# Rotary pair exchange by DMA in the second attention, and a new order of the constants' loads

## The chip, the cores and the metric

The kernel runs on the 8 cores of one Trainium2 chip. Each core computes two of the sixteen sequences, and no data goes between cores. The metric is the device time in microseconds of the slowest core. Three executions before the change took 357.9, 358.66 and 380.54 us (median 358.66); the profiled one took 357.62 us.

## What is computed

One macaron block over x of shape (16, 256, 128): a half-weighted attention-and-experts layer, a retention layer, and the same half-weighted layer again, with the same weights. The rotation of queries and keys is the part that the change touches:

```
def _rope(x, theta):
    angles = jnp.arange(seq)[:, None] * theta
    cos, sin = jnp.cos(angles)[None, None], jnp.sin(angles)[None, None]
    x1, x2 = (x[..., 0::2], x[..., 1::2])
    return jnp.concatenate([x1 * cos - x2 * sin, x1 * sin + x2 * cos], axis=-1)
...
x = x + 0.5 * _L0_ffn_ref(_layernorm(x), ...)     # first attention, router, 31 experts
x = x + _L0_attn_ref(_layernorm(x), ...)          # retention
x = x + 0.5 * _L0_ffn_ref(_layernorm(x), ...)     # second attention, router, 31 experts
```

In `_L0_ffn_ref`: rms norm, q, k and v with biases, rotation, causal softmax attention with 16 heads of 64, output projection, then a shared and 31 routed experts with the top 3 gates.

## The kernel before

Every engine has its program written out by hand, in order, with semaphores between them. The layers are called FFN0, RET and FFN1. An attention has 16 units (`UNITS`): 2 sequences by 8 pairs of heads. A unit is one 128x512 tile: 128 partitions are two heads of 64 features, the first 256 columns are queries over the sequence and the last 256 are keys. The features of a rotary pair lie in neighbouring partitions, so the rotation needs each partition's neighbour: that is the exchange.

`attention(layer)` exists once for each engine and steps over u. In step u:

- PE: masks of unit u (L993), transposes of the normalised probabilities of unit u-3 (L1016), their product with the values of unit u-4 (L1029, L1030), scores of unit u (L1002), then `pair` (L941): the projections of unit u+3 into one PSUM bank. `made_beside(u)` gives that unit; unit 15 is made in step 13, with none in step 12, where the output projection of the first sequence stands (L972).
- VectorE (DVE): reciprocal of the sums of unit u-1 (L1486), the maxima of unit u (L1491, L1492), then `rotate` of unit u+3.
- ScalarE (ACT): copies, the four exponentials of unit u (L734), and for some units `biased` (L706, L707).
- GpSimd (POOL): the four normalisations of unit u-1 (L596), then `rotated` of unit u+3, the addition that ends its rotation (L553).

So POOL must do the addition of unit u+3 before the normalisations of unit u, and PE needs these in step u+3.

`rotate` has two forms. Units of `BY_ACT` and the first three have their projections and biases copied to SBUF by `biased`; then VectorE does a shuffle over partitions (L1476) and two 128x512 multiplies in SBUF with cos and sin (L1478, L1479). The other units are read by VectorE from PSUM: a shuffle (L1464), two 128x256 multiplies with cos from PSUM (L1466) and two with sin from SBUF (L1471). In FFN1 units 0, 1, 2, 4, 6, ... 14 take the first form and 3, 5, ... 15 the second.

At the start of FFN1 POOL runs `entered`: addition of unit 0, of unit 1, then `rsqrt` (L547) for the second sequence. VectorE rotates units 0 and 1, adds the retention's result (`retained`), takes the variance, rotates unit 2, waits for that `rsqrt` and normalises two tiles of z (L1415), which PE then transposes (L947). After unit 15's addition, POOL does the `rsqrt` of the first sequence's second norm and then the normalisations of units 13 and 14.

SyncE (SP) issues every DMA in one order and waits in that order: first weights, then pieces of the expert weights (`STREAM`), each as soon as its slot is free, then, after the first attention, the retention's weights.

Of the kernel before, what the change touches and what calls it, by code (L numbers as in the profile page):

```python
# [49 lines left out]
UNITS = CB * HP  # L50
# [13 lines left out]
QKS = 3  # L64
BY_ACT = {FFN0: (3, 4, 6, 8, 10), FFN1: tuple(range(4, UNITS, 2))}
# [125 lines left out]
def build(nc, x_in, ins, out):  # L191
    ctx = ExitStack()
    with ctx:
# [59 lines left out]
        qk_tile, swap_tile = e_tile[0:QKS], e_tile[QKS:QKS + 2]  # L253
# [99 lines left out]
        s_ready, s_mask = sem("s_ready"), sem("s_mask")  # L353
# [16 lines left out]
        qk_acc = signal("qk_acc", UNITS, RUNITS)  # L370
        reads = lambda layer, by: sum(by_act(layer, u) == by for u in range(RUNITS if layer == RET else UNITS))
        qk_read_act = Signal(sem("qk_read_act"), [reads(layer, True) for layer in range(3)])
        qk_read_dve = Signal(sem("qk_read_dve"), [reads(layer, False) for layer in range(3)])
        qk_swap, qk_mul, qk_rot = signal("qk_swap", UNITS, RUNITS), signal("qk_mul", UNITS, RUNITS), signal("qk_rot", UNITS, RUNITS)
# [25 lines left out]
        def qk_read(layer, u):  # L400

            by = by_act(layer, u)
            signal_ = qk_read_act if by else qk_read_dve
            return signal_.sem, signal_.at(layer, sum(by_act(layer, n) == by for n in range(u + 1)))

# [72 lines left out]
        late = ("ow", "decay", "rcos", "rsin", "rwo")  # L478
# [4 lines left out]
        def _(sp):  # L483
# [19 lines left out]
            for c, (n, a, b) in enumerate(STREAM):  # L503
# [18 lines left out]
        def _(pool):  # L522
# [412 lines left out]
        def _(pe):  # L935
# [109 lines left out]
            def attention(layer):  # L1045
                for u in range(UNITS + LAG):
# [194 lines left out]
            def retention():  # L1241
                pair(RET, RET_EARLY)
# [125 lines left out]
        def _(dve):  # L1368
# [81 lines left out]
            def rotate(layer, u):  # L1450

                tile, swapped = qk_tile[u % QKS], swap_tile[u % 2]
                if u >= 2:
# [5 lines left out]
                if not by_act(layer, u):  # L1459
# [8 lines left out]
                    last.then_inc(qk_read_dve.sem, 1)  # L1468
# [4 lines left out]
                    last.then_inc(qk_mul.sem, 1)  # L1473
                else:
# [3 lines left out]
                    dve.tensor_tensor(two(tile), two(tile), table(cosT), ALU.mult)  # L1478
# [353 lines left out]
```

## Time and profile before

| | us |
|---|---|
| median of three executions | 358.66 |
| the profiled execution | 357.62 |
| its span, slowest core (core 1) | 355.8 |
| its spans over the eight cores | 352.5 to 355.8 |
| second attention on core 1, about | 227 to 292 |
| busy over the span: PE | 326.4 (92%) |
| DVE | 291.7 (82%) |
| ACT | 263.0 (74%) |
| POOL | 189.0 (53%) |
| mean granted TensorE clock, core 1 and core 5 | 0.979 and 0.995 |

The profile's span runs from the first to the last instruction of one core; 1.8 us of the execution lie outside it. Busy time is a union over an engine's instructions. A matmul's end is modelled and matmuls overlap, so a busy PE is judged here by the spacing of starts. The granted clock is a share of full speed, 2.4 GHz.

### The profile page before, as it was taken

The page shows a single profiled execution, that of the slowest core. Times are in us where ns is not written, and L with a number is a line of the kernel's source. Part 1 is how long each engine was busy: PE and PEld are TensorE (multiplying, and loading weights), DVE is VectorE, ACT ScalarE, POOL GpSimd, SP SyncE. Part 2 cuts the span into 40 slices and gives each one's busy share as a digit, 9 for nine tenths or more (in the row PEclk, how much of TensorE's full clock was granted, in tenths as well). Part 3 has the DMA queues.
Part 4 walks back from the last instruction along what each step waited for, and adds up shares of the span by engine and source line. Part 5 has one row for each costly group of instructions (what it writes and reads, how often), then busy time and mean ns, then how long its engine had stood idle before and what let it go on. Part 6 is the DMA issues. An engine that isn't in the chain of part 4 may idle for free.

```text
span 355.8 us, 7744 instructions; the slowest of 8 cores (352.5 to 355.8 us)
## 1 busy us (share of the span) xinstructions
PE 326.4 (92%) x2656; PEld 283.5 (80%) x2656; DVE 291.7 (82%) x819; ACT 263.0 (74%) x738; POOL 189.0 (53%) x276
## 2 busy tenths in 40 slices
PE   8768889899999999999998899799999999999996
PEld 7556657688788898987888788577788878999995
DVE  4997997968487999898789658979995738799895
ACT  3857987868958787763655757588887785789893
POOL 2445897998373433031347753479999726211100
PEclk9988989999999999999999999899999999999999
DMA  6920661012600000000000000000000000000000
GB/s 147 240 80 26 197 193 31 0 32 62 199 2 0 3 1 2 0 4 0 2 0 2 2 2 0 2 1 2 3 0 3 2 0 2 1 2 3 15 3 15
DMA packets 8918, 11.37 MB, mean 32 GB/s; under 512 B 1456, under 2 KB 6448, under 8 KB 8752
## 3 DMA queue, kind: packets, MB, share of 16 engines
q1 hardware_dynamic: 8880, 10.88, 10.9%
q8 instruction: 21, 0.34, 0.4%
q14 instruction: 17, 0.14, 0.1%
HBM read 10.62 MB, written 0.26 MB: 31 GB/s over the span
## 4 chain that ended last, share of the span: by engine, by line
PE 48%; DVE 26%; POOL 14%; ACT 7%; issue 4%; DMA 1%; SPq 0%; DVEq 0%; POOLq 0%
POOL G L596 8%; PE scores L941 7%; PE bank L941 5%; PE bank L972 5%; PE bank L1157 5%; POOL E L553 4%; PE transposes L1157 4%; PE transposes L941 4%; PE scores L1148 4%; DVE gated L1609 4%; DVE V L1605 3%; PE transposes L1016 3%; PE scores L1002 3%; PE bank L1029 2%; DVE E L1476 2%
## 5 line engine op out<-in xcount | busy, mean ns | idle before, releaser
L596 POOL TENSOR_SCALAR G<-G,rinv 128x128 f32<-128x128 f32 (+1 forms) x128 | 66.0, 532 | 5.2 <-DVE rinv L1486 5.2
L553 POOL TENSOR_TENSOR E<-E 128x512 f32<-128x512 f32 x34 | 44.6, 1312 | 38.1 <-DVE E L1479 21.1
L1609 DVE TENSOR_TENSOR gated<-V,gated 128x256 fp32r<-128x256 f32 x128 | 61.3, 484 | 0.0
L734 ACT ACTIVATE G<-scores,negm 128x128 f32<-128x128 f32 (+1 forms) x128 | 52.1, 422 | 12.4 <-DVE negm L1492 12.0
L613 POOL TENSOR_SCALAR gated<-V 128x256 fp32r<-128x256 f32 x30 | 14.9, 498 | 74.4 <-DVE V L1605 71.2
L1605 DVE TENSOR_TENSOR V<-V,scores 128x256 f32<-128x256 f32 x124 | 51.0, 412 | 3.0 <-PE scores L1148 1.2
L824 ACT ACTIVATE gated<-V 128x256 fp32r<-128x256 f32 x98 | 40.4, 413 | 15.4 <-DVE V L1605 15.1
L809 ACT ACTIVATE V<-scores,c_cols 128x256 f32<-128x256 f32 x86 | 39.8, 470 | 7.6 <-PE scores L941 5.9
L1148 PE MATMUL scores<-gates,sel 128*128 128x256 f32 x124 | 37.9, 309 | 6.5 <-DVE V L1605 6.3
L1002 PE MATMUL scores<-E 64*128 64x128 f32 x384 | 31.3, 297 | 2.5 <-POOL E L553 2.5
L1157 PE MATMUL transposes<-gated,hi_rew 128*128 128x256 f32 x124 | 32.7, 285 | 0.0
L1148 PEld LDWEIGHTS scores<-gates,sel 128*128 128x128 f32 x124 | 23.1, 187 | 11.4 <-DVE V L1605 10.5
L1002 PEld LDWEIGHTS scores<-E 64*128 64x128 f32 x384 | 25.0, 195 | 8.7 <-issue 5.7
L1016 PE MATMUL transposes<-c_identf,G 128*128 128x128 f32 x192 | 27.4, 279 | 4.7 <-POOL G L596 4.4
L1157 PE MATMUL bank<-gated,hi_rew 128*128 128x256 f32 x124 | 31.6, 288 | 0.1
L718 ACT ACTIVATE PT<-transposes 128x768 f32<-128x768 f32 x32 | 26.2, 820 | 3.2 <-PE transposes L1016 3.2
L1016 PEld LDWEIGHTS transposes<-c_identf,G 128*128 128x128 f32 x192 | 21.3, 141 | 8.1 <-POOL G L596 6.9
L734 ACT ACTIVATION_READ_ACCUMULATOR G<-scores,negm 128x1 f32 x128 | 26.6, 207 | 0.0
L941 PE MATMUL scores<-actH,hi_rew 128*128 128x256 f32 x84 | 23.9, 284 | 0.0
L1157 PEld LDWEIGHTS bank<-gated,hi_rew 128*128 128x128 f32 x124 | 23.0, 189 | 0.9 <-DVE gated L1609 0.5
L941 PE MATMUL scores<-actH,lo_rew 128*128 128x256 f32 x84 | 23.6, 282 | 0.0
L1157 PEld LDWEIGHTS transposes<-gated,hi_rew 128*128 128x128 f32 x124 | 23.5, 189 | 0.0
(316 smaller groups left out, 1017.7 us busy)
## 6 DMA issues: line engine op xcount, KB each, us to landing
C<-in_rew SPq DMA_DIRECT2D x8, 256.0 KB, 6.2
E<-in_rew SPq DMA_DIRECT2D x4, 256.0 KB, 3.2
c_decay<-in_decay SPq DMA_DIRECT2D x1, 1024.0 KB, 7.3
G<-in_wv SPq DMA_DIRECT2D x2, 256.0 KB, 5.4
c_ow<-in_ow SPq DMA_DIRECT2D x1, 512.0 KB, 5.2
c_rwo<-in_rwo SPq DMA_DIRECT2D x1, 512.0 KB, 8.5
N<-in_rew SPq DMA_DIRECT2D x2, 256.0 KB, 2.7
E<-in_rwv SPq DMA_DIRECT2D x2, 256.0 KB, 4.8
```

The lines of the kernel that those rows point to most:

```text
L553: pool.tensor_tensor(dst, dst, swapped, ALU.add).then_inc(qk_rot.sem, 1)
L596: last = pool.tensor_scalar(w, w, rinv[:, n % NPB, q, h:h + 1], 1.0, ALU.mult, ALU.mult)
L734: last = act.activation(prob[:, u % NPB, h, a:b], S[u % 2][:, h, a:b], ACT.Exp, bias=negm[:, u % 2, q, h:h + 1], accum_out=rsum[:, u % NPB ...
L809: act.activation(hsb[e % NH], h_ps(e), ACT.Gelu, bias=col("shb1") if k == 0 else col("reb1", k - 1)).then_inc(h_out.sem, 1)
L824: act.activation(gated_hi(e), hsb[e % NH], ACT.Copy).then_inc(hi_out_act.sem, 1)
L941: last = pe.matmul(dst, w if tok is None else y, y if tok is None else w, start=k == 0, stop=k == 2)
L1002: last = pe.matmul(S[u % 2][:, h, at:at + P], qk[r, 0, q_at:q_at + P], qk[r, 1, k_at:k_at + P], start=False, stop=at == 2 * P)
L1016: last = pe.transpose(pt_ps[h][:, q * P:(q + 1) * P], w[:, q * P:(q + 1) * P], W["identf"][:, :])
L1148: pe.matmul(gate_ps(e), sel[:, k - 1:k].broadcast_to((PARTS * SLOT, P)), gT[:, batch[g]], start=True, stop=True).then_inc(gb_acc.sem, 1)
L1157: last = pe.matmul(y_ps[g], weights[n][:, at:at + P], h, start=(k, j) == (0, 0), stop=(k, j) == (EXPERTS, 2))
L1605: dve.tensor_tensor(hsb[e % NH], hsb[e % NH], gate_ps(e), ALU.mult).then_inc(hg_out.sem, 1)
L1609: dve.tensor_tensor(gated_lo(e), hsb[e % NH], gated_hi(e).bitcast(F32), ALU.subtract)\
```

## The change

In FFN1, units 1 to 15 lose their partition shuffle. VectorE writes the product with sin into a tile `turn` (one of two), SP sends its even partitions to the odd ones of `swap_tile` and its odd to the even ones, 64 partitions of 2 KB in each of two DMAs, and POOL subtracts the arrived tile where it added. Units 3 to 15 are now all read from PSUM by VectorE in four 128x256 multiplies; ScalarE's `biased` stays for units 0, 1 and 2 alone. The reader of a bank that PE waits for is now counted by `qk_cos`. FFN0 and RET keep their shuffles. The output weights `ow` (512 KB) are issued right behind the sixth expert piece with a semaphore of their own; `rcos`, `rsin`, `decay` and `rwo` (1.8 MB) are issued behind the retention's weights, and PE and VectorE wait for them at the retention's first use.

```diff
-BY_ACT = {FFN0: (3, 4, 6, 8, 10), FFN1: tuple(range(4, UNITS, 2))}
+DMA_FROM = {FFN0: UNITS, FFN1: 1}
+BY_ACT = {FFN0: (3, 4, 6, 8, 10), FFN1: ()}
...
+        def swap_pairs(engine, layer, u):
+
+            engine.wait_ge(qk_mul.sem, qk_mul.at(layer, u + 1))
+            if u >= 2:
+                engine.wait_ge(qk_rot.sem, qk_rot.at(layer, u - 1))
+            for odd in range(2):
+                engine.dma_start(swap_tile[u % 2][odd::2, :], turn_tile[u % 2][1 - odd::2, :]).then_inc(s_swapped[u % 2], 16)
...
-        late = ("ow", "decay", "rcos", "rsin", "rwo")
+        late = ("rcos", "rsin", "decay", "rwo")
...
-                if c == C_PIECES - 2:
-                    for m in late:
-                        sp.dma_start(W[m][:, :], ins[m]).then_inc(s_late, 16)
...
+            for c in range(SLOTS):
+                stream(c)
+            sp.dma_start(W["ow"][:, :], ins["ow"]).then_inc(s_ow, 16)
+            for c in range(SLOTS, len(STREAM)):
+                stream(c)
...
+            for m in late:
+                sp.dma_start(W[m][:, :], ins[m]).then_inc(s_late, 16)
+            for u in range(DMA_FROM[FFN1], UNITS):
+                swap_pairs(sp, FFN1, u)
...
             def rotated(layer, u):
 
                 dst, swapped = (rqk_tile[u], rswap_tile[u]) if layer == RET else (qk_tile[u % QKS], swap_tile[u % 2])
+                if by_dma(layer, u):
+                    pool.wait_ge(qk_cos.sem, qk_cos.at(layer, u + 1))
+                    pool.wait_ge(*swapped_by_dma(layer, u))
+                    pool.tensor_tensor(dst, dst, swapped, ALU.subtract).then_inc(qk_rot.sem, 1)
+                    return
...
-                            pe.wait_ge(s_late, 16 * len(late))
+                            pe.wait_ge(s_ow, 16)
...
             def retention():
+                pe.wait_ge(s_late, 16 * len(late))
...
+                if (u, i) == (0, 1):
+                    dve.wait_ge(s_late, 16 * len(late))
...
-                if u >= 2:
+                if u >= 2 and not by_dma(layer, u):
                     dve.wait_ge(qk_rot.sem, qk_rot.at(layer, u - 1))
...
+                turn = turn_tile[u % 2]
+                if by_dma(layer, u) and u >= 2 and by_dma(layer, u - 2):
+                    dve.wait_ge(*swapped_by_dma(layer, u - 2))
+                if not by_act(layer, u) and not by_dma(layer, u):
...
+                elif not by_act(layer, u):
...
+                    dve.wait_ge(qk_acc.sem, qk_acc.at(layer, u + 1))
+                    for dst, by in ((turn, sinT), (tile, cosT)):
+                        for c, bias in enumerate((qbh[:, hp:hp + 1], col("kb", hp))):
+                            last = dve.scalar_tensor_tensor(out=two(dst)[:, c, :], in0=ps[:, c, :], scalar=bias, in1=by[:, :],
+                                                            op0=ALU.add, op1=ALU.mult)
+                        last.then_inc((qk_mul if by is sinT else qk_cos).sem, 1)
+                elif by_dma(layer, u):
+                    dve.wait_ge(*qk_read(layer, u))
+                    dve.tensor_tensor(two(turn), two(tile), table(sinT), ALU.mult).then_inc(qk_mul.sem, 1)
+                    dve.tensor_tensor(two(tile), two(tile), table(cosT), ALU.mult).then_inc(qk_cos.sem, 1)
```

How the instructions move on VectorE, in two steps of the second attention. E is the tile of queries and keys (and of their exchange), CS the cos and sin tables, bank a PSUM bank. Before, the rotations of units 4 and 5 with the reciprocal and maxima between them:

```order
L1476 STREAM_SHUFFLE E<-E 128x512
L1478 TENSOR_TENSOR E<-E,CS 128x512
L1479 TENSOR_TENSOR E<-E,CS 128x512
L1486 RECIPROCAL rinv<-rsum 128x4
L1491 TENSOR_REDUCE negm<-scores 128x2
L1492 TENSOR_REDUCE negm<-scores 128x2
L1464 STREAM_SHUFFLE E<-bank 128x512
L1466 SCALAR_TENSOR_TENSOR E<-bank,qbh,CS 128x256
L1466 SCALAR_TENSOR_TENSOR E<-bank,c_cols,CS 128x256
L1471 SCALAR_TENSOR_TENSOR E<-E,qbh,CS 128x256
L1471 SCALAR_TENSOR_TENSOR E<-E,c_cols,CS 128x256
```

Now the same place:

```order
L1519 SCALAR_TENSOR_TENSOR E<-bank,qbh,CS 128x256
L1519 SCALAR_TENSOR_TENSOR E<-bank,c_cols,CS 128x256
L1519 SCALAR_TENSOR_TENSOR E<-bank,qbh,CS 128x256
L1519 SCALAR_TENSOR_TENSOR E<-bank,c_cols,CS 128x256
L1538 RECIPROCAL rinv<-rsum 128x4
L1543 TENSOR_REDUCE negm<-scores 128x2
L1544 TENSOR_REDUCE negm<-scores 128x2
L1519 SCALAR_TENSOR_TENSOR E<-bank,qbh,CS 128x256
L1519 SCALAR_TENSOR_TENSOR E<-bank,c_cols,CS 128x256
L1519 SCALAR_TENSOR_TENSOR E<-bank,qbh,CS 128x256
L1519 SCALAR_TENSOR_TENSOR E<-bank,c_cols,CS 128x256
```

Both units now have the same four multiplies, the first two of them with sin, and no shuffle. On SP, from the sixth expert piece on; before:

```order
L510 DMA N<-in_rew 128x384
L510 DMA C<-in_rew 128x2x256 x2
L506 DMA c_ow<-in_ow 128x1024
L506 DMA c_decay<-in_decay 128x2048
L506 DMA c_rcos<-in_rcos 128x256
L506 DMA c_rsin<-in_rsin 128x256
L506 DMA c_rwo<-in_rwo 128x1024
L510 DMA C<-in_rew 128x2x256 x2
```

Now the same place:

```order
L527 DMA N<-in_rew 128x384
L531 DMA c_ow<-in_ow 128x1024
L527 DMA C<-in_rew 128x2x256 x4
L527 DMA E<-in_rew 128x512
L527 DMA N<-in_rew 128x512
```

And at the end of SP's order, from the retention's last weights to the exchanges, now:

```order
L538 DMA E<-in_rwg 128x512 x2
L540 DMA c_rcos<-in_rcos 128x256
L540 DMA c_rsin<-in_rsin 128x256
L540 DMA c_decay<-in_decay 128x2048
L540 DMA c_rwo<-in_rwo 128x1024
L423 DMA E<-E 64x512 x30
```

Four loads moved behind the retention's weights, and thirty exchanges stand between them and the stores of the result. In POOL's order nothing moves; fifteen of its additions become subtractions.

## Rows read from the trace of the kernel before

**Rows 1.** windows, core 1 then 5: PE, PEld, DVE, ACT, POOL, clock, DMA, GB/s

```profile
228.00:232.00 4.00, 3.96 (x16) 3.22 (x14) 3.24 (x9) 2.51 (x9) 1.67 (x3) 0.57 0.00 0
227.00:292.00 65.00, 64.27 (x581) 51.87 (x578) 50.66 (x135) 54.40 (x185) 51.86 (x82) 0.97 0.01 2
...
228.00:232.00 4.00, 4.00 (x34) 3.11 (x32) 3.72 (x11) 3.77 (x13) 3.77 (x5) 1.00 0.01 2
```

**Rows 2.** timeline of PE, core 1: start, us, line, operation; masks and transposes

```profile
238.36 0.39 PE L993 MATMUL scores<-c_maskneg,c_identb 128*128 128x256 bf16 x2
...
249.16 0.39 PE L993 MATMUL scores<-c_maskneg,c_identb 128*128 128x256 bf16 x2
249.39 0.84 PE L1016 MATMUL transposes<-c_identf,G 128*128 128x128 f32 x6
...
252.65 0.39 PE L993 MATMUL scores<-c_maskneg,c_identb 128*128 128x256 bf16 x2
...
266.82 0.39 PE L993 MATMUL scores<-c_maskneg,c_identb 128*128 128x256 bf16 x2
```

**Rows 3.** timeline of PE, core 1: the places where it waits, wait in brackets

```profile
225.57 0.30 PE L947 MATMUL bank<-c_identf,N 128*128 128x128 f32 x1 [1.26 <-DVE N L1415]
226.69 0.33 PE L947 MATMUL bank<-c_identf,N 128*128 128x128 f32 x1 [0.81 <-DVE N L1415]
...
237.54 0.39 PE L941 MATMUL bank<-actH,hi_wq 128*128 128x256 f32 x1 [0.22 <-DVE E L1466]
...
267.38 0.87 PE L1016 MATMUL transposes<-c_identf,G 128*128 128x128 f32 x6 [0.16 <-POOL G L596]
```

**Rows 4.** timeline of POOL, core 1: normalisations of three units

```profile
239.75 2.58 POOL L596 TENSOR_SCALAR G<-G,rinv 128x128 f32<-128x128 f32 x4
...
243.56 1.95 POOL L596 TENSOR_SCALAR G<-G,rinv 128x128 f32<-128x128 f32 x4
...
273.71 1.62 POOL L596 TENSOR_SCALAR G<-G,rinv 128x128 f32<-128x128 f32 x4
```

**Rows 5.** timeline of VectorE, core 1: a multiply from SBUF, one from PSUM

```profile
240.31 0.81 DVE L1478 TENSOR_TENSOR E<-E,CS 128x512 f32<-128x512 f32 x1
...
243.67 0.47 DVE L1466 SCALAR_TENSOR_TENSOR E<-bank,c_cols,CS 128x256 f32<-128x256 f32 x1
```

**Rows 6.** timeline of VectorE, core 1, before the second batch is turned

```profile
219.23 0.74 DVE L1476 STREAM_SHUFFLE E<-E 128x512 f32<-128x512 f32 x1
220.00 1.21 DVE L1478 TENSOR_TENSOR E<-E,CS 128x512 f32<-128x512 f32 x1
...
225.09 1.54 DVE L1415 TENSOR_SCALAR N<-x,mv,rs 128x128 f32<-128x128 f32 x2
```

**Rows 7.** timeline of POOL, core 1: the addition of unit 0

```profile
219.38 1.28 POOL L553 TENSOR_TENSOR E<-E 128x512 f32<-128x512 f32 x1 [4.99 <-DVE E L1479]
```

**Rows 8.** DMA issues of the page: count, KB each, us from issue to landing

```profile
E<-in_rwq SPq DMA_DIRECT2D x1, 256.0 KB, 3.4
out_x<-N SPq DMA_DIRECT2D x2, 128.0 KB, 1.9
```

**Rows 9.** timeline of SP: two issues back to back

```profile
92.32 0.90 SPq L515 DMA_DIRECT2D E<-in_rwg  x2
```

**Rows 10.** the table rcos by tile: who reads it, first and last start

```profile
L1445 DVE TENSOR_TENSOR E<-bank,c_rcos x6: 671/674/692, 149.9 to 195.3; 128x512 f32<-128x512 f32 x6
```

**Rows 11.** timeline of PE, core 1, the end of the attention

```profile
275.30 0.94 PE L1002 MATMUL scores<-E 64*128 64x128 f32 x12
...
284.05 0.82 PE L1016 MATMUL transposes<-c_identf,G 128*128 128x128 f32 x6
```

**Rows 12.** timeline of VectorE, core 1, the same stretch

```profile
276.63 0.68 DVE L1492 TENSOR_REDUCE negm<-scores 128x2 f32<-128x512 f32 x1
```

**Rows 13.** timeline of POOL, core 1, the same stretch

```profile
279.65 1.27 POOL L553 TENSOR_TENSOR E<-E 128x512 f32<-128x512 f32 x1 [2.03 <-DVE E L1471]
281.02 0.71 POOL L547 TENSOR_TENSOR rs<-wv,half_neg 128x2 f32<-128x2 f32 x1
```

More of the change, by code:

```diff
@@ L251, in build @@
         two = lambda ap: ap.rearrange("p (c s) -> p c s", c=2)
-        qk_tile, swap_tile = e_tile[0:QKS], e_tile[QKS:QKS + 2]
+        qk_tile, swap_tile, turn_tile = e_tile[0:QKS], e_tile[QKS:QKS + 2], e_tile[6:8]
         rqk_tile = e_tile
@@ L352, in build @@
         s_spread, s_turned = sem("s_spread"), sem("s_turned")
-        s_ready, s_mask = sem("s_ready"), sem("s_mask")
+        s_ready, s_mask, s_ow = sem("s_ready"), sem("s_mask"), sem("s_ow")
         s_pool0 = sem("s_pool0")
@@ L370, in build @@
         qk_acc = signal("qk_acc", UNITS, RUNITS)
+        by_dma = lambda layer, u: layer != RET and u >= DMA_FROM[layer]
+        s_swapped = [sem(f"s_swapped{j}") for j in range(2)]
         reads = lambda layer, by: sum(by_act(layer, u) == by for u in range(RUNITS if layer == RET else UNITS))
         qk_read_act = Signal(sem("qk_read_act"), [reads(layer, True) for layer in range(3)])
-        qk_read_dve = Signal(sem("qk_read_dve"), [reads(layer, False) for layer in range(3)])
-        qk_swap, qk_mul, qk_rot = signal("qk_swap", UNITS, RUNITS), signal("qk_mul", UNITS, RUNITS), signal("qk_rot", UNITS, RUNITS)
+        qk_read_dve = signal("qk_read_dve", 0, RUNITS)
+        qk_swap, qk_mul, qk_rot = Signal(sem("qk_swap"), [DMA_FROM[FFN0], RUNITS, DMA_FROM[FFN1]]), signal("qk_mul", UNITS, RUNITS), signal("qk_rot", UNITS, RUNITS)
+        qk_cos = signal("qk_cos", UNITS)
         s_acc = signal("s_acc", UNITS, RUNITS)
@@ L400, in qk_read @@
         def qk_read(layer, u):
+            if layer != RET and not by_act(layer, u):
+                return qk_cos.sem, qk_cos.at(layer, u + 1)
             by = by_act(layer, u)
@@ L404, in qk_read, with swapped_by_dma @@
             return signal_.sem, signal_.at(layer, sum(by_act(layer, n) == by for n in range(u + 1)))
+        def swapped_by_dma(layer, u):
+            before = sum(by_dma(l, n) for l in range(layer) for n in range(UNITS) if n % 2 == u % 2)
+            return s_swapped[u % 2], 32 * (before + sum(by_dma(layer, n) for n in range(u + 1) if n % 2 == u % 2))
+        def swap_pairs(engine, layer, u):
[4 more added lines that the diff above has]
+                engine.dma_start(swap_tile[u % 2][odd::2, :], turn_tile[u % 2][1 - odd::2, :]).then_inc(s_swapped[u % 2], 16)
         def high_done(layer, e):
@@ L501, in _, with stream @@
                 sp.dma_start(raw[n], ins[n]).then_inc(s_weight["small"], 16)
-            for c, (n, a, b) in enumerate(STREAM):
-                if c == C_PIECES - 2:
-                    for m in late:
-                        sp.dma_start(W[m][:, :], ins[m]).then_inc(s_late, 16)
+            def stream(c):
+                n, a, b = STREAM[c]
                 before = [k for k in range(c) if SLOT_OF[k] == SLOT_OF[c]]
@@ L1458, in rotate @@
                     return
-                if not by_act(layer, u):
+                turn = turn_tile[u % 2]
+                if by_dma(layer, u) and u >= 2 and by_dma(layer, u - 2):
+                    dve.wait_ge(*swapped_by_dma(layer, u - 2))
+                if not by_act(layer, u) and not by_dma(layer, u):
                     hp = unit(u)[1]
@@ L1467, in rotate @@
                                                         op0=ALU.add, op1=ALU.mult)
-                    last.then_inc(qk_read_dve.sem, 1)
+                    last.then_inc(qk_cos.sem, 1)
                     dve.wait_ge(qk_swap.sem, qk_swap.at(layer, u + 1))
@@ L1473, in rotate @@
                     last.then_inc(qk_mul.sem, 1)
+                elif not by_act(layer, u):
+                    hp = unit(u)[1]
+                    ps = two(qk_ps(layer, u))
+                    dve.wait_ge(qk_acc.sem, qk_acc.at(layer, u + 1))
[8 more added lines that the diff above has]
+                    dve.tensor_tensor(two(tile), two(tile), table(cosT), ALU.mult).then_inc(qk_cos.sem, 1)
                 else:
@@ L1477, in rotate @@
                     dve.wait_ge(qk_swap.sem, qk_swap.at(layer, u + 1))
-                    dve.tensor_tensor(two(tile), two(tile), table(cosT), ALU.mult)
+                    dve.tensor_tensor(two(tile), two(tile), table(cosT), ALU.mult).then_inc(qk_cos.sem, 1)
                     dve.tensor_tensor(two(swapped), two(swapped), table(sinT), ALU.mult).then_inc(qk_mul.sem, 1)
```

## The prediction

> **What bounds the kernel now.** I read the profile in this order: windows by stage, the spacing of PE's starts in the second attention, PE's waits there, then VectorE and POOL at the same moments, and last the landings of DMAs. The change adds and removes engine work in the second attention alone, so that is the stretch to read. In it PE is busy 64.27 of 65 us [rows 1]. Since ends of matmuls are modelled, I look at starts. From the masks of one step to those of the next it takes 3.49 us where PE waits for nothing (249.16 to 252.65); over eight steps (238.36 to 266.82) it takes 28.46, or 3.56 [rows 2]. So PE's own work sets the pace, and only 28.46 - 8 x 3.49 = 0.5 us of those steps is waiting, plus 0.22 and 0.16 at the two places with a wait written beside them [rows 3]. The reader is to see that an engine which loses work here can give back less than 1 us, whatever it loses. What makes PE wait is POOL. Four normalisations take it 2.58 us in one step, 1.95 in the next, and 1.62 where VectorE is idle [rows 4]. The first length stands beside multiplies of VectorE with two operands in SBUF, which are stretched too (0.81); a multiply that reads PSUM runs undisturbed at 0.47 [rows 5]. With one addition of 1.27 [rows 13] POOL needs 3.85 or 3.22 us a step, 3.5 on average, as much as PE.
>
> The other waits of PE in this layer stand at its start: 1.26 and 0.81 us for the two tiles of z of the second sequence [rows 3]. Behind them core 1 ran four microseconds at a mean clock of 0.57, that is mostly at 1.2 GHz; core 5, with the same program, stayed at 1.00 [rows 1].
>
> **The exchange's latency, D.** No row shows a copy from SBUF to SBUF. D is the time from VectorE's product with sin to both halves landed. The nearest row below is the store of the result, 128 KB in 1.9 us, the bytes of one half; the nearest above is a 256 KB load that was first in its burst, 3.4 us [rows 8], as many bytes as both halves. Two issues on SP lie 0.47 us apart (0.90 for two of 0.43) [rows 9]. With 0.1 us for a semaphore (my estimate), D is 0.1 + 0.47 + 1.9 = 2.5 at the low end and 0.1 + 3.4 = 3.5 at the high end. I take 2.7, near the store, because each half has its bytes; 0.2 is added since the two halves share the DMA engines.
>
> **The change part by part.**
>
> Steady steps. VectorE: a shuffle of 0.74 goes [rows 6], and all four multiplies read PSUM at 0.47 [rows 5], so nothing of VectorE's stands against POOL. POOL's normalisations should all take 1.62, so POOL needs 1.62 + 1.27 = 2.9 us a step against PE's 3.49, and ScalarE loses twelve activations that nobody on the path waits for. All of PE's small waits go: -(0.5 + 0.22 + 0.16), about -0.9.
>
> What D adds there is a wait in POOL, with the normalisations queued behind it. Count from the end of scores(u): maxima 1.0, product with sin 0.9 (two of 0.47), D, subtraction 1.27, normalisations 1.62, 0.1 for semaphores, together D + 4.9. PE wants them for its transposes two steps and 0.97 later (masks follow the end of scores by 0.74, the transposes the masks by 0.23 [rows 2]): 2 x 3.49 + 0.97 = 7.95. So D below 3.05 costs nothing, and above it each step costs a third of the excess, because the loop closes over three steps. At 2.7 the cover is 0.35 us.
>
> The start. The chain is on VectorE: rotate units 1 and 2, then the two z tiles. Unit 1's shuffle goes, but its multiply will stand against POOL's addition of unit 0 (219.38 to 220.66), as the 1.21 us multiply did before [rows 6, 7]; I take nothing for it (its bound is -0.74). POOL's part is new: product of unit 1 at 219.9, + D = 222.6, subtraction to 223.9, then the `rsqrt` of 0.71 [rows 13] queued behind it, to 224.7; VectorE reached the z tiles at 225.09 [rows 6]; without unit 2's shuffle it would at 224.35, its rotation of unit 2 collides with that subtraction and gives some 0.5 back, 224.9. The tiles took 1.54 with POOL's addition of unit 2 beside them [rows 6]; that now comes later, and I take 0.4 for each (an estimate), so the second is there at 225.7 and PE starts on it at 225.9. PE began its second transpose at 226.69. That is -0.8.
>
> The end. In step 13 unit 15's subtraction stands ahead of an `rsqrt` and of unit 13's normalisations. Scores(13) end at 275.30 + 0.94 = 276.24 [rows 11], maxima at 277.3 [rows 12], product with sin at 278.15, + 2.7 and 0.1 = 280.95, subtraction to 282.2, `rsqrt` to 283.0, normalisations to 284.6; before, the addition began at 279.65 [rows 13]. PE stands at their transposes at 284.05 [rows 11]. That is +0.55, and the end of the attention passes it on.
>
> The loads. `ow`, `rcos`, `rsin`, `decay` and `rwo` cost nothing. No engine waits for a DMA in the first attention after 20 us. `ow` now starts earlier than before. `rcos`, the first of the four that is read, is read at 149.9 us [rows 10] and would be issued behind weights whose last issue ends at 93.2 [rows 9]; the first sequence's experts are the cover, some 50 us, and without it each microsecond late would hold VectorE's rotation. SP's queue is free of other work until the result's store, so the exchanges queue behind nothing. Fewer loads beside the first attention could help, but there VectorE's weight splits explain POOL's long normalisations; I take zero.
>
> **A rule against the change.** The trace shows bytes of a pair at a cost in the landing (3.4 for 256 KB against 1.9 for 128) [rows 8]. The Trainium skill, page "DMA: Bandwidth & Descriptors", section "Rules for kernel authors", says that two transfers to disjoint halves of the partitions serialise and are not worth splitting. By that rule one lands after the other; it is a rival below.
>
> **The sum**: -0.9 - 0.8 + 0.55 = about -1.2 us, 0.3%. It is made against the profiled execution, 357.62; the undisturbed executions shown (357.62, 357.9, 358.66) have a mean of 358.06, 0.6 below the median, and I set the forecast from it: 356.8. About 2% (7 us) is what a measurement of this kernel can tell from no change, so this is no change.
>
> **The rivals.**
>
> 1. The clock comes back. PE's wait at the start shrinks from 2.07 to about 1.4 us, and the stretch at 0.57 may not follow on the slowest cores. Four microseconds at 0.57 do the work of 2.3 [rows 1]; that gives another -1.7: 355.1. Against it: core 5 had the same wait and no drop, so the wait alone does not decide, and one of eight cores with a drop is enough.
>
> 2. The exchange is late, the other side. If each half lands after the other, D = 0.1 + 1.9 + 1.9 = 3.9. The steady loop is 0.85/3 = 0.28 longer for 12 steps, +3.4 - 0.9; the end pays 1.2 more, +1.75; the start gains nothing. That is +4.2, 362.3. At D = 3.5: +1.8 - 0.9, +1.35 at the end, -0.2 at the start, +2.0, or 360. The balance tips near D = 3.2: +0.6 - 0.9, +1.05, -0.5. For it: no copy of this kind is in the trace. Against it: only fixed time that isn't shared makes it so long.
>
> 3. POOL is relieved, but the start gives nothing, since POOL's `rsqrt` behind the subtraction holds the z tiles until 226.7. Then -0.9 + 0.55: 357.7.
>
> **How the numbers follow.** Forecast 0.5, rival 1 0.15, rival 2 0.2, rival 3 0.15. The forecast's own range is 355.8 to 358; with rivals the range is 354 to 361, which leaves out the worst of rival 2 and a double gain. None of the cases reaches 7 us but a D of five microseconds or more, or clock changes in both attentions: faster 0.02, same 0.95, slower 0.03.
>
> **What would show it.** On VectorE, no shuffle after unit 0 in the second attention and multiplies of 0.47. On POOL, normalisations of 1.62 in every step and a wait of about 0.5 us ahead of each subtraction, released by a DMA. On SP's issues, 128 KB exchanges landing in 2.0 to 2.3 us. On PE, masks 3.49 apart, and a wait of about half a microsecond for unit 13's normalisations. The prediction is wrong if PE waits for POOL in the steady steps, if the exchanges take over 2.7 us to land, or if time moves in the first attention.

## The result, and the profile after

The changed kernel takes 357.3 us (median of 20 executions) against 358.61 for the kernel before, measured beside it: a ratio of 0.9968, interval 0.9959 to 0.9978, or about -1.15 us. Executions like the one of 380.54 us before the change, over 1.5% above the fastest of their kernel or with the cores of one die over 1% longer than the others at a lower clock, are left out of every ratio and count here. The profiled execution took 356.91 us. Nothing that 2% could tell apart has happened, and 356.8 was forecast. The sum behind that forecast came out differently, as its terms show below, so the agreement of the two numbers is luck in part.

The spans and clocks of the eight cores, in the per-core view:

```profile
core 1: 355.1 us, clock 0.990
core 4: 353.7 us, clock 0.994
core 7: 351.9 us, clock 0.998
```

Core 1 is the slowest again; it was 355.8 at 0.979. Of the engines' busy times, at the head of the page, VectorE's falls from 291.7 to 284.3, ScalarE's from 263.0 to 258.1 and POOL's from 189.0 to 184.9:

```profile
PE 324.1 (91%) x2656; PEld 282.0 (79%) x2656; DVE 284.3 (80%) x801; ACT 258.1 (73%) x726; POOL 184.9 (52%) x276
```

**The steady steps.** Core 1 after, POOL's timeline, with wait and releaser in brackets (L628 are the normalisations, L582 is the subtraction, here of units 6 and 7):

```profile
240.28 1.28 POOL L582 TENSOR_TENSOR E<-E 128x512 f32<-128x512 f32 x1
241.53 1.63 POOL L628 TENSOR_SCALAR G<-G,rinv 128x128 f32<-128x128 f32 x4
244.98 1.27 POOL L582 TENSOR_TENSOR E<-E 128x512 f32<-128x512 f32 x1 [1.82 <-DMA E<-E]
246.23 1.63 POOL L628 TENSOR_SCALAR G<-G,rinv 128x128 f32<-128x128 f32 x4
```

The normalisations take 1.63 in every step, where they took 2.58 and 1.95 [rows 4]. VectorE's four multiplies read PSUM at 0.47 to 0.48. In place of POOL's work stands a wait for the DMA, here 1.82. PE's masks and waits on the same core:

```profile
240.29 0.39 PE L1025 MATMUL scores<-c_maskneg,c_identb 128*128 128x256 bf16 x2
...
243.76 0.39 PE L1025 MATMUL scores<-c_maskneg,c_identb 128*128 128x256 bf16 x2
...
247.24 0.39 PE L1025 MATMUL scores<-c_maskneg,c_identb 128*128 128x256 bf16 x2
247.91 0.87 PE L1048 MATMUL transposes<-c_identf,G 128*128 128x128 f32 x6 [0.28 <-POOL G L628]
...
251.21 0.39 PE L1025 MATMUL scores<-c_maskneg,c_identb 128*128 128x256 bf16 x2
```

Two steps of 3.47, then one of 3.97. The long one is that of unit 7, for which POOL waited.

**The exchange.** From VectorE's product with sin (its second half ran 240.95 to 241.43, so it is read from the end) to the subtraction at 244.98, D, the exchange's latency, was 3.55 us for unit 7. Over the 93 subtractions that POOL waited for on eight cores, D has a median of 2.76 and reaches 4.66. The page gives 30 issues:

```profile
E<-E SPq DMA_DIRECT2D x30, 128.0 KB, 2.1
```

So 2.7 was right for the median, but there is a second population. The transfers of core 1 in two stretches of 3 us, unit 6 first, then unit 7 (packets and their share; the last rows are issues, KB and landing):

```profile
q1 hardware_dynamic: 160, 0.26, 23.2%
issues: line engine op xcount, KB each, median us to landing
E<-E SPq DMA_DIRECT2D x2, 128.0 KB, 2.0
...
q1 hardware_dynamic: 158, 0.26, 24.2%
q8 instruction: 1, 0.02, 1.9%
issues: line engine op xcount, KB each, median us to landing
E<-E SPq DMA_DIRECT2D x2, 128.0 KB, 2.8
```

Beside unit 7 one packet of 16 KB passes on the queue "q8 instruction". Of the 120 exchanges (15 on each core), 26 have such a packet starting within 2.7 us behind the product: their median D is 3.37. The other 94 have 2.75. Ten of these exceed 3.0, and eight of the ten are unit 15. The transfers of core 1 from unit 15's product (276.42) to the landing:

```profile
q1 hardware_dynamic: 160, 0.26, 22.5%
q14 instruction: 1, 0.01, 1.1%
issues: line engine op xcount, KB each, median us to landing
E<-E SPq DMA_DIRECT2D x2, 128.0 KB, 2.3
```

On all eight cores a packet of 8 KB on another queue, "q14 instruction", starts 1.74 to 2.24 us behind that product; the packet of q8 starts at 3.03 to 3.22, when most of D (3.24 to 3.67) is over. So unit 15 is held by q14's packet first of all. The long ones met by q8 are units 3, 7, 10 and 14, as its packets come every 10 to 20 us. The kernel before has as many packets of q8 (21 on either page), where no exchange could meet them.

**The start.** The two waits of 1.26 and 0.81 us [rows 3] have become one:

```profile
224.89 0.49 PE L979 MATMUL bank<-c_identf,N 128*128 128x128 f32 x2 [1.38 <-DVE N L1448]
```

VectorE and POOL still hold each other there. VectorE's multiply of unit 1 with cos takes 1.78 us, where the multiply with sin just ahead of it took 0.68 (the one that met POOL before the change took 1.21 [rows 6]):

```profile
219.03 1.78 DVE L1525 TENSOR_TENSOR E<-E,CS 128x512 f32<-128x512 f32 x1
```

Beside it POOL adds unit 0, then subtracts unit 1 behind its exchange and takes the rsqrt for z:

```profile
218.59 1.67 POOL L585 TENSOR_TENSOR E<-E 128x512 f32<-128x512 f32 x1 [5.00 <-DVE E L1531]
221.90 1.28 POOL L582 TENSOR_TENSOR E<-E 128x512 f32<-128x512 f32 x1 [1.64 <-DMA E<-E]
223.29 1.08 POOL L574 TENSOR_TENSOR rs<-wv,half_neg 128x2 f32<-128x2 f32 x1
```

The earlier multiply (218.43 to 219.11) kept its 0.68 though POOL's addition had begun at 218.59; that addition took 1.67 instead of 1.27.

**Unit 12.** D shows at one more place, on every core. Behind the subtraction of unit 12 POOL has a multiply for the experts' input of the first sequence (0.73) and only then the normalisations of unit 9, which PE wants in step 12. Core 2:

```profile
261.38 1.28 POOL L582 TENSOR_TENSOR E<-E 128x512 f32<-128x512 f32 x1 [0.61 <-DMA E<-E]
262.62 0.73 POOL L594 TENSOR_TENSOR N<-N,c_g1row 128x256 f32<-128x256 f32 x1
263.33 1.64 POOL L628 TENSOR_SCALAR G<-G,rinv 128x128 f32<-128x128 f32 x4
```

```profile
265.02 0.87 PE L1048 MATMUL transposes<-c_identf,G 128*128 128x128 f32 x6 [0.19 <-POOL G L628]
```

D was 2.76 for that unit. From masks(10) to masks(13) PE takes 13.66 to 13.69 us on all eight cores, and 13.27 to 13.28 in a kernel without these exchanges (start_dma below): 0.4 is lost there. It is 13.68 to 13.70 before the change too, when POOL's long normalisations stood there.

**The end.** POOL waits 3.09 us for unit 15, and PE (second fence) meets two waits that it did not have, one for that subtraction and one for unit 13's normalisations:

```profile
279.65 1.26 POOL L582 TENSOR_TENSOR E<-E 128x512 f32<-128x512 f32 x1 [3.09 <-DMA E<-E]
```

```profile
280.97 0.94 PE L1034 MATMUL scores<-E 64*128 64x128 f32 x12 [0.20 <-POOL E L582]
283.25 0.87 PE L1048 MATMUL transposes<-c_identf,G 128*128 128x128 f32 x6 [0.39 <-POOL G L628]
```

**All cores.** Times on PE from the first projection of FFN1 (mean 212.60 us into the span before, 212.55 after, so the program ahead of it kept its time). "Dropped" cores need over 4.6 us from masks(1) to masks(2), the others 3.5 to 3.65: their clock fell to its lower level, 1.2 GHz, behind the wait for z. The medians are over cores that did not drop.

| | first to masks(1) | masks(1) to (13) | masks(13) to context(13) | in all | cores dropped |
|---|---|---|---|---|---|
| before | 13.01 | 45.51 | 14.31 | 72.83 | 5 |
| after | 12.16 | 44.95 | 15.60 | 72.75 | 2 |
| difference | -0.85 | -0.56 | +1.29 | -0.1 | |

On a core whose clock stays up, the change is worth a tenth of a microsecond. On the mean of all eight it is 73.69 to 73.09, and the latest core goes from 75.28 to 74.05, by the size of what was measured. These are two profiled executions; the clocks recorded with the others, told further below, agree with them.

### The profile page after: what moved, and what is told of

Same layout as the page of the kernel before. It is cut to its first block, busy times and chain, and to the rows that moved or that the text cites. A ratio compares the mean times of both kernels' runs of the same rounds, so it can differ in the third digit from the quotient of the medians.

```text
span 355.1 us, 7766 instructions; the slowest of 8 cores (351.9 to 355.1 us)
## 1 busy us (share of the span) xinstructions
PE 324.1 (91%) x2656; PEld 282.0 (79%) x2656; DVE 284.3 (80%) x801; ACT 258.1 (73%) x726; POOL 184.9 (52%) x276
## 4 chain that ended last, share of the span: by engine, by line
PE 46%; DVE 23%; POOL 14%; ACT 6%; issue 4%; DMA 4%; SPq 1%; DVEq 0%; POOLq 0%; ACTq 0%
POOL G L628 8%; PE scores L973 7%; PE bank L973 5%; PE bank L1189 4%; PE bank L1004 4%; PE transposes L1189 4%; PE transposes L973 4%; PE scores L1180 4%; DVE gated L1661 4%; POOL E L585 3%; DMA E<-E 3%; DVE V L1657 3%; PE transposes L1048 3%; PE scores L1034 3%; PE bank L1061 2%
## 5 line engine op out<-in xcount | busy, mean ns | idle before, releaser
L628 POOL TENSOR_SCALAR G<-G,rinv 128x128 f32<-128x128 f32 (+1 forms) x128 | 61.4, 498 | 4.6 <-DVE rinv L1538 4.6
L1034 PE MATMUL scores<-E 64*128 64x128 f32 x384 | 30.4, 292 | 2.7 <-POOL E L585 2.5
L1034 PEld LDWEIGHTS scores<-E 64*128 64x128 f32 x384 | 24.2, 189 | 8.7 <-issue 5.0
L582 POOL TENSOR_TENSOR E<-E 128x512 f32<-128x512 f32 x15 | 19.1, 1275 | 16.9 <-DMA E<-E 16.9
```

What stands on the lines that cost most here:

```text
L628: last = pool.tensor_scalar(w, w, rinv[:, n % NPB, q, h:h + 1], 1.0, ALU.mult, ALU.mult)
L1034: last = pe.matmul(S[u % 2][:, h, at:at + P], qk[r, 0, q_at:q_at + P], qk[r, 1, k_at:k_at + P], start=False, stop=at == 2 * P)
```

## The experiments

All start from the changed kernel. `DMA_FROM` was replaced by a set of units; those of FFN1 outside it are shuffled by VectorE, from unit 3 on straight from PSUM unless they are in `BY_ACT`.

| kernel | units by DMA | ratio to before | interval | undropped cores: masks(1); to (13); to context(13); in all | dropped |
|---|---|---|---|---|---|
| loads_only | none | 0.9999 | 0.9987 to 1.0012 | 13.01; 45.52; 14.31; 72.82 | 4 |
| exchange_only | 1 to 15 | 0.9959 | 0.9942 to 0.9976 | 12.18; 45.17; 15.42; 72.71 | 2 |
| last_kept | 1 to 14 | 0.9949 | 0.9929 to 0.9969 | 12.18; 45.21; 14.31; 71.71 | 0 |
| start_kept | 3 to 15 | 1.0034 | 1.0016 to 1.0052 | 13.02; 45.45; 15.53; 74.04 | 4 |
| more_issues | 1 to 15 | 1.0112 | 1.0095 to 1.0128 | 12.81; 47.97; 15.60; 76.38 | 7 |
| one_by_one | 1 to 15 | 1.0240 | 1.0227 to 1.0254 | 12.96; 49.18; 16.19; 78.33 | 6 |
| shuffle_psum | none | 0.9976 | 0.9962 to 0.9990 | 13.00; 44.35; 14.31; 71.67 | 5 |
| every_other | 1, even ones | 0.9946 | 0.9932 to 0.9960 | 12.18; 46.08; 14.31; 72.54 | 3 |
| start_only | 1, 2 | 0.9932 | 0.9905 to 0.9959 | 12.15; 45.52; 14.31; 71.98 | 0 |
| start_dma | 1, 2 | 0.9906 | 0.9880 to 0.9932 | 12.16; 44.17; 14.31; 70.64 | 0 |
| fetch_moved | 1 to 15 | 1.0029 | 1.0010 to 1.0047 | 12.17; 44.97; 15.64; 72.71 | 3 |

(more_issues and one_by_one have the figures of core 2.) At 2% only one_by_one is told from no change; the smaller differences are read by their intervals. more_issues, one_by_one and start_dma rest on 4 or 5 executions, every_other and start_only on 6, the others on 11 or 12. The four times are those of one profiled execution each.

**The loads alone, the exchange alone.** In loads_only no unit is exchanged and the even ones are back with ScalarE; in exchange_only the loads are at their old place:

```diff
-DMA_FROM = {FFN0: UNITS, FFN1: 1}
-BY_ACT = {FFN0: (3, 4, 6, 8, 10), FFN1: ()}
+DMA_UNITS = {FFN0: (), FFN1: ()}
+BY_ACT = {FFN0: (3, 4, 6, 8, 10), FFN1: tuple(range(4, UNITS, 2))}
```
```diff
+                if c == C_PIECES - 2:
+                    sp.dma_start(W["ow"][:, :], ins["ow"]).then_inc(s_ow, 16)
+                    for m in late:
+                        sp.dma_start(W[m][:, :], ins[m]).then_inc(s_late, 16)
...
-            for m in late:
-                sp.dma_start(W[m][:, :], ins[m]).then_inc(s_late, 16)
```

> The rotation is that of the kernel before (shuffles on VectorE, ScalarE reading the even units from 4 on); only the loads have the new order. My account: the loads cost and give nothing, since no engine waits for a DMA in the first attention after 20 us and rcos is read 50 us after it lands: the ratio to the kernel before is 1.000 within 0.001. Rival (the gain of the changed kernel is in the loads, as less traffic stands beside the first attention): 0.997, the whole measured gain, and the exchange is worth nothing.

> The exchange by DMA with the loads in their old place, ahead of the seventh piece. My account: the whole gain stays, 0.997 (-1.1 us), because it comes from the second attention. Rival (the loads): 1.000. If both changes give some, the two ratios of this run and the one with the loads alone multiply to 0.997.

The loads gave 0.9999 and the exchange 0.9959. The step "loads 0" holds, and all that follows is in the second attention.

**Unit 15 back to the shuffle.** `FFN1: tuple(range(1, UNITS - 1))`.

> Units 1 to 14 exchanged by DMA, unit 15 shuffled from PSUM on VectorE. My account: the last exchange stands in POOL ahead of the rsqrt and of unit 13's normalisations and costs the end of the attention; in the changed kernel masks(13) to context(13) took 15.3 to 15.6 us against 14.3 before. Without it that goes back to 14.3 to 14.5, about 1 us less than the changed kernel: 0.9935 to 0.995 against before. Rival (the end is late because everything in front of it came earlier, so PE meets POOL there whatever form unit 15 has): masks(13) to context(13) stays at 15.3 to 15.6 and the ratio at 0.997.

The end went back to 14.31 on every core, as before the change, and the whole stretch to 71.71: 1.0 us less than after. The ratio moved less (0.9949), and its interval overlaps that of the changed kernel. A third of the microsecond is given back behind this stretch: from context(13) to the end the kernel takes 68.35 us, against 68.01 after (means of eight cores).

**Units 1 and 2 back to the shuffle.** `FFN1: tuple(range(3, UNITS))`.

> Units 1 and 2 shuffled on VectorE, units 3 to 15 exchanged by DMA. My account: the start gave 0.9 us on PE (first masks 13.0 us behind the start of the first pair before, 12.15 after) and, through PE's shorter wait, fewer cores at the low clock (five of eight before, two of eight after). Without it the first masks are at 13.0 again, four to six cores drop, and the ratio is 0.999 to 1.000. Rival (the clock has nothing to do with the start): +0.9 us alone, 0.9995, with two cores or fewer dropped. Rival (the start is worth nothing): 0.997.

First masks at 13.02 again and four cores dropped, as expected. But the result is 1.0034, slower than before, not equal: without the start nothing pays for the end (15.53), and the thirteen steady exchanges give back only 45.51 to 45.45. So I took the steady steps to have gained next to nothing, which is too little: the same exchanges gave 44.95 to 45.21 in the changed kernel and three others. In this one VectorE stands idle for 0.30 us ahead of unit 12's multiplies on all eight cores, waiting for nothing that the profile shows, and masks(12) to masks(13) take up to 7.09 us, 6.33 to 6.74 in the changed kernel. Core 1:

```profile
257.05 0.48 DVE L1521 SCALAR_TENSOR_TENSOR E<-bank,qbh,CS 128x256 f32<-128x256 f32 x1 [0.30 <-issue]
```

**A longer D.** Two kernels, the second half a little later, or after the first has landed:

```diff
-            for odd in range(2):
-                engine.dma_start(swap_tile[u % 2][odd::2, :], turn_tile[u % 2][1 - odd::2, :]).then_inc(s_swapped[u % 2], 16)
+            for odd, a, b in ((0, 0, T // 2), (0, T // 2, T), (1, 0, T)):
+                engine.dma_start(swap_tile[u % 2][odd::2, a:b], turn_tile[u % 2][1 - odd::2, a:b]).then_inc(s_swapped[u % 2], 16)
```
```diff
             for odd in range(2):
+                if odd:
+                    sem_, value = swapped_by_dma(layer, u)
+                    engine.wait_ge(sem_, value - 16)
```

> Each exchange goes as three DMAs instead of two (the first half in two pieces of columns), the same bytes; the third issue starts half a microsecond later, so D (product with sin to both halves landed) is about 3.25 instead of 2.76. My account (D above 3.05 costs a third of the excess in each of 12 steps, the end pays D in full, the start 0.3): 0.8 + 0.5 + 0.3 = +1.6 us against the changed kernel, a ratio of 1.001 to the kernel before, and PE waiting for POOL's normalisations in most steps. Rival (the cover is larger than I counted, since steps in which D reached 3.1 to 3.6 made PE wait 0.2 us at most): masks stay 3.47 apart, only the end and the start pay, +0.7 us, 0.999.

> The queue of SP waits until the first half has landed before it issues the second; nothing else differs. D is then about 0.1 + 1.9 + 0.1 + 2.0 + 0.1 = 4.2 us. This puts my rival 2 on the chip (there 3.9). My account: 12 steps at a third of 4.2 - 3.05, +4.6, the end +1.45, the start +0.8: +6.8 us against the changed kernel, 363.9 or a ratio of 1.016. Rival (a wider cover, 3.5): 12 x 0.23 + 2.25 = +5 us, 1.011. If the transfers took no part in the pace at all: +1.5 us, 1.001.

The median D is 3.39 and 4.09. Both are far slower than forecast. In one_by_one, PE's masks and its wait on core 1:

```profile
247.80 0.39 PE L1028 MATMUL scores<-c_maskneg,c_identb 128*128 128x256 bf16 x2
251.27 0.39 PE L1028 MATMUL scores<-c_maskneg,c_identb 128*128 128x256 bf16 x2
252.84 0.88 PE L1051 MATMUL transposes<-c_identf,G 128*128 128x128 f32 x6 [1.17 <-POOL G L631]
256.14 0.39 PE L1028 MATMUL scores<-c_maskneg,c_identb 128*128 128x256 bf16 x2
```

Steps of 3.47 stand beside one of 4.87: the loop pays once in three steps, at units 7 and 10, the full excess. Unit 7 had D = 4.44 there, and 3.47 + 4.44 - 3.05 = 4.86. The same sum gives all 16 such steps of more_issues to 0.03 us, 14 of one_by_one to 0.03 (the other two to 0.11), and the eleven of the changed kernel in which D exceeds 3.05 to 0.02. So the threshold of 3.05 and the third were right for these units. Three places were missing. At unit 4 the step is D + 1.17 (3.97 at 2.79, 4.55 at 3.38, 5.28 at 4.11): it costs 0.4 at the median D already. I take the reason to be that there are not yet three steps of lead behind it, which no run shows apart. At unit 12 the cover is 3.05 - 0.73 = 2.3 as well, by the multiply shown above: masks(10) to masks(13) take 14.29 to 14.34 us on seven cores of more_issues, that is D + 10.9 at a D of 3.38 to 3.41 for unit 12, and D + 10.9 in the changed kernel too. So what unit 10 costs when its D is long, up to 0.4, step 12 gives back. And on four cores of more_issues the exchange of unit 1, half a microsecond longer, ran into the packet of q8; on core 0, POOL's subtraction of unit 1:

```profile
224.50 1.26 POOL L582 TENSOR_TENSOR E<-E 128x512 f32<-128x512 f32 x1 [4.08 <-DMA E<-E]
```

and PE's transposes of z:

```profile
227.89 0.66 PE L979 MATMUL bank<-c_identf,N 128*128 128x128 f32 x2 [4.22 <-DVE N L1448]
```

D was 5.2 to 5.7 on these four, masks(1) stood at 15.1 to 15.5 instead of 12.16, and seven cores dropped their clock. The price of D has a cliff that no linear term shows.

**No exchange at all, or every other unit.** `FFN1: ()`, and `FFN1: (1,) + tuple(range(2, UNITS, 2))`.

> No exchange by DMA: every unit from 1 on is shuffled on VectorE straight from PSUM, as the odd ones were before; ScalarE copies only units 0 to 2. This asks if the relief of POOL needs the DMA or only the end of the even units' multiplies on SBUF. VectorE's step is then 0.64 for the shuffle, 0.39 + 0.39 + 0.52 + 0.62 for the multiplies, 0.1 + 0.34 + 0.63 for reciprocal and maxima: 3.63 us against PE's 3.47. My account: VectorE sets the pace, masks 3.6 apart, POOL's normalisations 1.8 to 1.95, the start as before: +0.5 us or so against the kernel before, 1.000 to 1.003. Rival (the normalisations at 2.58 were all that held PE): the steps are 3.48 apart and the ratio is 0.998.

> Units 1, 2 and the even ones by DMA, the odd ones from 3 on shuffled from PSUM on VectorE. My account: the start is that of the changed kernel (first masks at 12.15), the end that of the kernel before (unit 15 is shuffled: masks(13) to context(13) 14.3), the steady steps between the two (44.9 to 45.5 us from masks(1) to masks(13)); 0.995 to 0.9965 against before. Rival (shuffled units put VectorE's multiplies on POOL's port again, and the exchanges' latency is paid on top): over 45.5, and the ratio at 0.998.

shuffle_psum is the surprise. Its steps are 3.47 with no wait of PE, and the stretch of 44.35 is shorter than the changed kernel's 44.95. VectorE did not set the pace: the two multiplies that read SBUF take 0.47 in one step of core 1, and 0.59 and 0.69 in the next, beside POOL's normalisations. POOL on core 1:

```profile
239.65 2.12 POOL L630 TENSOR_SCALAR G<-G,rinv 128x128 f32<-128x128 f32 x4
241.75 1.26 POOL L587 TENSOR_TENSOR E<-E 128x512 f32<-128x512 f32 x1
243.00 1.78 POOL L630 TENSOR_SCALAR G<-G,rinv 128x128 f32<-128x128 f32 x4
```

With 1.27, that is 3.39 and 3.05 us a step, below PE's 3.47: what had to go was the 2.58 beside the even units' 128x512 multiplies on SBUF, not the shuffle. In every_other the rival's stretch held (46.08), as both prices are paid, but its ratio of 0.998 did not: 0.9946 is measured, at the edge of my account.

**The two together.** In start_dma units 1 and 2 are exchanged and the rest shuffled from PSUM; start_only is the same with the even units at ScalarE as before the change: `FFN1: (1, 2)`.

> Units 1 and 2 exchanged by DMA, units 3 to 15 shuffled from PSUM on VectorE, ScalarE copying only units 0 to 2: the good half of two earlier runs. Read off those: first masks at 12.15 (the kernel with all exchanges), masks(1) to masks(13) 44.35 (the kernel shuffled from PSUM), masks(13) to context(13) 14.31, together 70.8 us behind the start of the first pair against 72.83 before on cores whose clock stays up; with fewer cores at the low clock as well, -2.0 to -2.6 us, a ratio of 0.993 to 0.9945 and better than either kernel. Rival (the exchange of unit 2 in POOL's queue holds the first steps, as 4.03 us from masks(4) to masks(5) in the changed kernel suggests): 0.4 to 1.2 us of it go at the fifth step, 0.996.

> The kernel before with one edit: units 1 and 2 exchanged by DMA, all others as they were (even ones copied by ScalarE and multiplied on SBUF). My account: the start gives its 0.87 us on the first masks, the other stretches stay at 45.5 and 14.3, and fewer cores than four of eight drop their clock: 0.9965 to 0.9975. Rival (POOL then meets its long normalisations earlier, and the time gained is given back at the fourth and fifth step): masks(5) stand at 26.9 as before, 0.999 to 1.000.

Two exchanges out of fifteen, in start_only, are worth no less than all fifteen: 0.9932 (the intervals touch at 0.9959). start_dma is at 0.9906, 3.4 us faster than before and faster than the changed kernel by more than the intervals. Three of its cores:

```profile
core 0: 350.9 us, clock 0.990
core 1: 351.1 us, clock 0.989
core 5: 352.5 us, clock 0.995
```

The fifth step costs nothing there. Both beat their forecast, and in both profiles no core dropped. 44.17 is what masks(1) to masks(13) takes with no wait of PE.

**The packets moved.** 40 waits of PE on a semaphore that has its value, at 9 us, where PE waits anyway:

```diff
             fill(FILL_SPREAD)
+            for _ in range(40):
+                pe.wait_ge(s_identf, 16)
```

> The changed kernel with 40 waits on a semaphore that has long its value, on PE between its fill and its wait for the spread table, at 9 us: they cost nothing there, but shift all that follows by 40 instructions in PE's program, so that its fetches (16 KB, one for 256 instructions by their count) fall about half a step, 1.9 us, earlier against the rotation. My account (an exchange that meets one of these fetches lands 0.4 to 2 us later): other units have the long D than 3, 7, 10, 14 and 15; where 7 and 10 are free of it, masks(7) to (8) and (10) to (11) are 3.47, and the end is 12.05 + D(15), 14.8 if 15 is free: 0.5 to 1 us less than the changed kernel, or the same if the fetches hit others that count. Rival (the long ones belong to the unit's place: the work beside it, the queue): D is long at 3, 7, 10, 14, 15 again and the ratio is 0.997.

The first projection of FFN1 stayed at 212.49 (mean of eight). The packets of q8 came 1.2 to 8.7 us earlier against it on core 1. Against the product of unit 6, the nearest starts 0.6 to 0.8 us behind on all eight cores, where it had been 2.4 to 4.6, so they belong to PE's program. The long D moved with them. Unit 6 now has 3.34 to 3.97 on all eight cores (2.77 to 2.98 before the move), unit 7 has 2.72 to 2.90 on all and its step is 3.47, unit 10 is long on one core. Unit 1 came to 3.0 on three cores, where PE's wait for z rose to 2.0. On the same three the packet of q8 now starts 1.75 to 1.79 us behind unit 15's product, beside that of q14, and D is 4.05 to 4.67; on the other five q8 still comes 3 us behind and D is 3.18 to 3.68. The packet of q14 stayed at 1.73 to 2.18, so it isn't PE's. There are 19 of q14 on the page of core 1 of the changed kernel, 18 in last_kept and 17 in start_dma and before the change, so they may come with SP's longer program; no run shows that apart. POOL on core 0:

```profile
280.46 1.26 POOL L582 TENSOR_TENSOR E<-E 128x512 f32<-128x512 f32 x1 [4.84 <-DMA E<-E]
```

and the end is 12.05 + D there too: 16.72. The mean in all went from 73.09 to 73.72, and the latest core from 74.05 to 75.53, in the fastest of twelve executions (357.71, median 359.0); cores that kept their clock took 72.71, as before the move. So forty instructions that cost nothing where they stand made the kernel 2 us slower (0.9968 to 1.0029), of which this profile shows 1.5. The expectation of a gain missed, the cause it was to tell apart did not.

## Why the prediction held, and where it didn't

**D.** 2.7 forecast, 2.76 the median. The two halves overlap: landings of 2.0 and 2.1 with 0.5 between their issues, and D rose to 4.09 when they were made to follow each other. The rule of the Trainium skill (page "DMA: Bandwidth & Descriptors", section "Rules for kernel authors") that two transfers to disjoint halves serialise would have D = 3.9; in the runs they share, and don't queue. What failed is that D was one number. The nearest rows carried no hint of a transfer that meets an instruction packet; unit 15 always met that of q14, at 3.2 to 3.7. The same skill, page "Runtime: NRT & Kernel Launch", section "Instruction fetch mechanics", states blocks of 16 KiB, 256 instructions, fetched by each sequencer's own DMA queue, at a cost that is mostly hidden. The trace agrees on the size and the queue of q8 (at 256 each, an estimate from that page, its 21 packets are 5376 instructions, and PE has 2656 matmuls with as many weight loads), and not on the size for q14, whose packets have 8 KB; the cost is hidden from PE and not from a small transfer that somebody waits for.

**Steady steps, -0.9.** Measured -0.56. The relief of POOL (1.62 in each step) and the threshold (3.05, charged once in three steps) came out as worked out. Both sides of the sum were mis-sized. All of PE's waits were worth 1.3 and not 0.9 (45.51 to 44.17, in start_dma), since I read them on core 1, where a late PE waits less for POOL (masks(4) to masks(6) take 7.33 us on it and 7.66 on core 0), and counted 0.16 at step 12, which takes 6.71 before and 6.33 in start_dma. Of these 1.3 the exchanges take 0.8 back, where I had put nothing: 0.3 around unit 4, where the cover is 2.3 and not 3.05, 0.4 at unit 12, where it is 2.3 by POOL's multiply of 0.73, and up to 0.5 at unit 7 on half of the cores. The prediction named PE waiting for POOL in the steady steps, and exchanges that take over 2.7 us to land, as signs of being wrong, and both were seen (0.28 and 2.8 at unit 7 of core 1).

**The start, -0.8.** Measured -0.85, on every core. The path to it was not the one described: VectorE's multiply was stretched to 1.78, and POOL's rsqrt to 1.08.

**The end, +0.55.** Measured +1.29, the largest miss of a term. On all eight cores masks(13) to context(13) is D + 12.05 to 0.01 us, with D of unit 15; at 2.7 that would be +0.44, near the forecast. The mis-sized number is D for the one unit whose D is paid in full: 3.2 to 3.7 behind the packet of q14.

**The loads, 0.** loads_only: 0.9999.

**The sum.** Measured -0.1, not -1.2, on a core whose clock stays up. That the ratio met the forecast is luck: the missing microsecond is supplied by the mechanism of rival 1, to which I gave 0.15 and a gain on top of the sum. Counted over the kernels, 18 of 32 core profiles with units 1 and 2 shuffled dropped their clock, and 10 of 56 with them exchanged at the usual D. On core 1 it still did, as before [rows 1]:

```profile
225.00:229.00 4.00, 4.00 (x21) 3.12 (x22) 3.97 (x11) 2.69 (x10) 1.28 (x1) 0.61 0.26 95
```

A drop costs 1.1 us in most cases and 2.2 to 2.4 in some. I had argued that one core of eight with a drop is enough; the count shows that the slowest core also has fewer ways to be slow. The clocks recorded with every execution say the same. Over 67 executions of the kernel before, the cores' mean granted clock is 0.988, and 34% of them are below 0.987; over 18 of the changed kernel it is 0.992, and 13%. The three kernels that shuffle units 1 and 2 have 0.987 to 0.988 and 33% or 34%. The five others that exchange them at the usual D have 0.991 to 0.992 and 6% to 17%, fetch_moved 0.991 and 21%. Why a core with the same wait of 1.38 drops and another doesn't stays open: the wait makes it likely and doesn't decide it. The clock's share was read off the traces and never switched by itself, so its -1.1 is what is left after the rest, and not shown apart; in start_only it would be 1.6 of 2.4. Rival 2's reasoning held as well: at D = 4.09 its mechanism gives 2.4%, more than its 362.3, because unit 4, unit 12 and the cliff at unit 1 were not in it.

## What to carry to other kernels

Ask for each instance of a latency what lead it has, and price it there: the same 2.76 us was free in most of the steady steps, cost 0.4 at unit 4 and at unit 12, and at unit 15 every tenth of D was paid. Before moving work off an engine, look for the cheaper form of the same work that doesn't disturb its neighbour: here reading PSUM instead of SBUF gave the steady steps more than the DMA did. And a change whose parts work in several stretches should be tried one stretch at a time, as two of fifteen exchanges held all of the gain. And when the total agrees with the forecast, compare the terms, as here a microsecond was lost at one place and came back at another.

## What the runs showed of the hardware

- Instruction packets lengthen a 128 KB copy between SBUF partitions that they meet. A packet of 16 KB on PE's queue takes D from 2.75 to between 3.0 and 3.6 mostly, up to 4.7; in more_issues, where D is 3.39, to between 5.2 and 5.7 at unit 1; one of 8 KB on the queue q14 takes it to between 3.2 and 3.7. Forty more instructions on PE moved the first kind and not the second.
- Two such copies on the halves of the partitions, issued 0.5 us apart, land 2.0 and 2.1 us after their issue; one that waits for the other gives D = 4.09 instead of 2.76.
- A 128x512 multiply of VectorE on SBUF takes 0.68, and 1.78 when it starts beside a POOL addition that is under way; that addition takes 1.67 instead of 1.27.
- A core whose granted clock falls to its lower level (1.2 GHz) behind the wait for z loses 1.1 us in most cases and 2.2 to 2.4 in some. With two waits there (1.26 and 0.81 us) 18 of 32 core profiles fell, with one of about 1.4 us 10 of 56.
